# A doubling tree in place of 128 row scans in the last mixer, with experts in pairs, dummies spread over the norms' waits, and attention tails in halves

## The diff under test

- **Last mixer.** The 128 scans go. The recurrence is cut into 8 levels (blocks of 1, 2, 4, ... 128 tokens): at a level, tokens in the odd block of a pair take from those in the even block, by the product of a decay prefix (of the odd token), a suffix (of the even one) and q.k. VectorE grows prefix and suffix from level to level, ScalarE keeps copies of them, TensorE transposes the suffixed sources, multiplies them with the masked q.k pairs and adds each level's weighted part into PSUM. After one softmax for all heads the same 8 levels are gone through again for the values.
- **Last experts.** Four pairs of experts; the weights are spread by matmuls against `ident`, and the outputs are added up in PSUM by TensorE.
- **Attention.** The last group's exponentials, outputs, transposes, division and output projection go by halves (128 tokens); the output projection stands in the attention's stage and the statistics of the next norm are taken in it. Masks of three of the four banks are added before the waits.
- **Norms.** Dummies are paced by the statistics' semaphores; ScalarE's table for the next stage is loaded inside the norm. The statistics of some norms are read from PSUM.
- **Routing.** `max` over 8 values and 6 fillers, `match_replace` and one product, in place of `max`, `max_index`, a cast, four products and a sum.
- **Loads.** A first small group and the input are loaded ahead of the rest; in the first layer's experts the first products come before the routing's end.

```diff
-WARM_NORM, WARM_ADDED, WARM_OF_NORMED = 5, 4, 2
-WARM_PROJECT, WARM_ATTEND, WARM_OUT, WARM_MEAN, WARM_GATE = 4, 2, 1, 3, 8
+WARM_STATS, WARM_VAR, WARM_SD, WARM_ADDED = 3, 2, 2, 6
+WARM_CHOOSE, WARM_PAIRS, WARM_SUMS, WARM_LEVEL = 6, 8, 3, 1
+WARM_WIDE, WARM_FINISH, WARM_SOFT, WARM_BACK = 3, 4, 3, 2
+WARM_PROJECT, WARM_ATTEND, WARM_OUT, WARM_MEAN, WARM_GATE = 3, 2, 1, 3, 8
...
+            sp.dma_start(net.packed["first"][:], net.w_dram["first"]).then_inc(net.landed["first"], 16)
             sp.dma_start(net.X[:], x_d).then_inc(x_landed, 16)
...
-                net.keep_warm(pe, sum(WARM_OF_NORMED if of_normed(s) else WARM_ADDED if steps[s][-1] is not None else WARM_NORM
-                                       for s in range(len(steps))))
+                net.keep_warm(pe, WARM_STATS)
+                for s in range(len(steps)):
+                    pe.wait_ge(var_ready, s + 1)
+                    net.keep_warm(pe, WARM_VAR)
+                    pe.wait_ge(sd_ready, s + 1)
+                    net.keep_warm(pe, WARM_ADDED if steps[s][-1] is not None else WARM_SD)
...
+    def strike():
         for t in range(NT):
-            last = dve.max(sel0[:, t, :], source[:, t, :])
+            last = dve.match_replace(struck[:, t, :], best[:, t, :], ranked[:, t, :], -HIGHEST)
         chain.link(last)
...
+            last_outputs(0)
+            for g in range(LAST):
+                turn_out(g, range(NT))
+            turn_out(LAST, (0,)).then_inc(turned, 1)
+            last_outputs(1)
...
+            if mix is None:
+                project(0)
+                turn_heads(1)
+                project(1)
...
+            def scale_heads(t):
+                dve.wait_ge(turned, t + 1)
+                o = PS[:, TURN[t], :].rearrange("p (h d) -> p h d", h=HEADS)
+                dve.reciprocal(net.orec[:, t, :], o[:, :, HD]).then_inc(rec_ready, 1)
+                dve.wait_ge(rec_ready, t + 1)
+                dve.tensor_tensor(net.V[:, t, :].rearrange("p (h d) -> p h d", d=HD), o[:, :, 0:HD],
+                                  bc(net.orec[:, t, :].unsqueeze(2), [P, HEADS, HD]), ALU.mult).then_inc(scaled if mix is None else written, 1)
...
+            def take_stats(t):
+                dve.wait_ge(projected, t + 1)
+                src = y
+                if dst is not None:
+                    src = dst
+                    dve.tensor_tensor(dst[:, t, :], y[:, t, :], (add if bias is None else net.R)[:, t, :], ALU.add).then_inc(written, 1)
+                    dve.wait_ge(written, t + 1)
+                dve.bn_stats(net.stats[:, t, :], src[:, t, :]).then_inc(stated, 1)
...
+            def turn(l):
+                if l == LAST:
+                    pe.wait_ge(q_mul, LAST)
+                else:
+                    pe.wait_ge(q_saved, l + 1)
+                if l >= 2:
+                    pe.wait_ge(q_taken, l - 1)
+                for hp in range(HP):
+                    src = suffix[:, hp * TOK:hp * TOK + P] if l == LAST else sources[l][:, hp * P:(hp + 1) * P]
+                    ins = pe.transpose(PS[:, 4 + l % 2, hp * P:(hp + 1) * P], src, w["ident"][:])
+                ins.then_inc(q_turned, 1)
+            def cross(l):
+                pe.wait_ge(q_taken, l + 1)
+                if l >= 2:
+                    pe.wait_ge(weighed, l - 1)
+                q_t = by_token[l % 2]
+                for hp in range(HP):
+                    for t in range(1 if l == LAST else NT):
+                        for h2 in range(2):
+                            h = 2 * hp + h2
+                            j, g = h % 4, h // 4
...
+                                rows = slice(M * t, M * t + M)
+                                rhs = low_pairs[rows, j, g, l, :] if l < 4 else high_pairs[rows, j, g, l - 4, :]
+                                ins = pe.matmul(PS[M * h2:M * h2 + M, 2 * (l % 2) + t, hp * M:(hp + 1) * M], q_t[rows, cols], rhs,
+                                                start=True, stop=True, skip_group_check=True)
+                ins.then_inc(crossed, 1)
...
+            def add(l):
+                pe.wait_ge(weighed, l + 1)
+                for i in range(2):
+                    bank, src = PS[:, 6 + i, :], weighted[l % 2][:, i * TOK:(i + 1) * TOK]
...
+                    else:
+                        ins = pe.matmul(odd(bank, l), w["ident"][:], packed(src, l), start=False, stop=False, skip_group_check=True)
+                ins.then_inc(added, 1)
...
+            for l in range(1, LEVELS):
+                if l + 1 < LEVELS:
+                    turn(l + 1)
+                cross(l)
...
+                add(l - 1)
+            add(LAST)
...
+            def save(l):
+                if l:
+                    act.wait_ge(q_mul, l)
+                act.activation(packed(sources[l], l), even(suffix if l else source_all, l), ACT.Identity).then_inc(q_saved, 1)
+                if l:
+                    act.wait_ge(p_mul, l)
+                act.activation(packed(prefixes[l], l), odd(prefix, l), ACT.Identity).then_inc(p_saved, 1)
...
+            def take_turned(l):
+                act.wait_ge(q_turned, l + 1)
+                if l >= 2:
+                    act.wait_ge(crossed, l - 1)
+                act.activation(by_token[l % 2], PS[:, 4 + l % 2, :], ACT.Identity).then_inc(q_taken, 1)
...
+            def grow(l):
+                r = 1 << l
+                p_even, p_odd, q_even = even(prefix, l), odd(prefix, l), even(suffix, l)
+                if l == 0:
+                    dve.wait_ge(suffixed, 1)
+                ends, starts = p_even[:, :, r - 1:r], p_odd[:, :, r - 1:r]
+                if l == LAST - 1:
+                    p_odd, ends, q_even, starts = p_odd[:, 1::2], ends[:, 1::2], q_even[:, 0::2], starts[:, 0::2]
+                shape = list(p_odd.shape)
+                dve.wait_ge(q_saved, l + 1)
+                dve.tensor_tensor(q_even, q_even, bc(starts, shape), ALU.mult).then_inc(q_mul, 1)
+                dve.wait_ge(p_saved, l + 1)
+                dve.wait_ge(q_mul, l + 1)
+                dve.tensor_tensor(p_odd, p_odd, bc(ends, shape), ALU.mult).then_inc(p_mul, 1)
+                dve.wait_ge(p_mul, l + 1)
...
+                    dve.wait_ge(p_saved, l + 1)
+                    src = PS[:, 2 * (l % 2):2 * (l % 2) + NT, 0:TOK].rearrange("p t (s c) -> p s t c", s=HP)
+                    dst, by = (a.rearrange("p (s t c) -> p s t c", s=HP, t=NT) for a in (weighted[l % 2], prefixes[l]))
+                    dve.tensor_tensor(dst, src, by, ALU.mult).then_inc(weighed, 1)
...
+            def values(n):
+                l, kept_n = order[n], kept[n % 2]
+                if acts[n]:
+                    pe.wait_ge(kept_act, sum(acts[:n + 1]))
+                else:
+                    pe.wait_ge(kept_dve, n + 1 - sum(acts[:n + 1]))
+                for g in range(2):
...
+                            else:
+                                rows = slice(M * t, M * t + M)
+                                at = h2 * TOK + hp * M
+                                ins = pe.matmul(odd(to, l), v_by_level[rows, l, h * DK:(h + 1) * DK], packed(kept_n[rows, at:at + M], l),
+                                                start=False, stop=n == LEVELS - 1, skip_group_check=True)
+                ins.then_inc(out_ready, 1)
...
+            def scale_soft(n):
+                l = order[n]
+                dve.wait_ge(slots_ready, NT)
+                dve.wait_ge(returned, n - 1)
...
+                else:
+                    dve.tensor_tensor(packed(scaled_soft[n % 2], l), odd(soft_slots, l), packed(prefixes[l], l), ALU.mult).then_inc(scaled, 1)
...
+            def keep(n):
+                l = order[n]
+                dve.wait_ge(returned, n + 1)
+                if n >= 2:
+                    dve.wait_ge(out_ready, n - 1)
+                src = PS[:, 2 * (n % 2):2 * (n % 2) + 2, 0:TOK].rearrange("p s (n c) -> p s n c", c=M)
+                dst = kept[n % 2][:, 0:2 * TOK].rearrange("p (s n c) -> p s n c", s=2, c=M)
+                m = w["tree_masks"][:, l * M:(l + 1) * M].unsqueeze(1).unsqueeze(1)
+                dve.tensor_tensor(dst, src, bc(m, [P, 2, HP, M]), ALU.mult).then_inc(kept_dve, 1)
...
+            def spread_weights(p):
+                if p >= 1:
+                    pe.wait_ge(x_ready, p)
+                for i in range(2):
+                    for t in range(NT):
+                        ins = pe.matmul(PS[:, SPREAD, i * TOK + t * P:i * TOK + (t + 1) * P], bc(net.cw[:, t, 2 * p + i:2 * p + i + 1], [P, P]), w["ident"][:],
+                                        start=True, stop=True, skip_group_check=True)
+                ins.then_inc(spread, 1)
...
+                for i in range(2):
+                    e, x = 2 * p + i, xT[p % 2][:, i * TOK:(i + 1) * TOK]
+                    pe.matmul(PS[:, UP_A[p % 2], i * TOK:(i + 1) * TOK], net.up_bf[:, e, 0:P], x, start=True, stop=True, skip_group_check=True)
```

(54 more changed lines are left out.)

1198 lines of the change are left out of this document (629 added, 569 removed), and 2 rows, old and new, of the table GROUPS.

## The program it belongs to

```python
x = x + layernorm(mixer(layernorm(x)))        # four times, alternating with
x = x + layernorm(experts(layernorm(x)))      # 8 experts, the top 2 chosen by max/top_k

def l3_attn(x, ...):                          # 256 tokens on a core, 128 channels
    q, k, v = silu(x @ Wq), silu(x @ Wk), x @ Wv
    log_f = log_sigmoid(x @ Wf1 @ Wf2)        # 8 heads x 64 slots
    s = 1 - exp(log_f)
    def step1(hk, t):                         # hk: 16 x 64 for each head
        hk = hk * exp(g_t) + k_t[:, None] * s_t[None, :]
        return hk, q_t @ hk                   # ok: 64 scores for each head and token
    qv = softmax(ok)
    def step2(hv, t):
        hv = hv * exp(g_t)[:, None] + s_t[:, None] * v_t[None, :]
        return hv, qv_t @ hv
    out = ov * sigmoid(x @ Wg1 @ Wg2)
    return (rms over the 16 channels of a head)(out) * norm_w @ Wo

def l3_ffn(x, ...):                           # 8 experts of 176, in bf16, and a shared one
    scores = sigmoid(x @ gate_w.T); sel = top_2(scores + expert_bias)
    for the chosen e: y += bf16(relu(bf16(score_e * x) @ up_e) ** 2) @ down_e
    return y + relu(x @ shared_up) ** 2 @ shared_down
```

## Baseline

| | before |
|---|---|
| time, median of 3 runs | 465.61 us (464.94 to 466.94) |
| profiled execution, its own time | 463.8 us |
| its span (slowest of 8 cores; 457.3 to 462.0) | 462.0 us |
| PE busy (2289 matmuls) | 350.8 us, 76% |
| DVE busy (779) | 269.6 us, 58% |
| ACT busy (345) | 169.0 us, 37% |
| POOL busy (102) | 69.3 us, 15% |
| granted TensorE clock, mean of a core | 0.889 to 0.905 |

### One profiled run, no edit

How to read it: one execution, slowest core, us unless ns; L and a number is a source line. 1 busy time by engine, 2 the same in 40 slices (tenths; PEclk the granted TensorE clock), 3 DMA queues, 4 the chain that set the end, 5 groups by cost and what they waited for, 6 DMA issues and landing times. The chain is left out here.

```text
span 462.0 us, 6642 instructions; the slowest of 8 cores (457.3 to 462.0 us)
## 1 busy us (share of the span) xinstructions
PE 350.8 (76%) x2289; PEld 208.1 (45%) x2289; DVE 269.6 (58%) x779; ACT 169.0 (37%) x345; POOL 69.3 (15%) x102
## 2 busy tenths in 40 slices
PE   0468777767678799788686868549898999895694
PEld 0346635444444599555264443235544444322232
DVE  2367943242463412363535445668999999984453
ACT  3345325452423744424543223296301010111362
POOL 2001100000000200000000000023465665440100
PEclk9979968999899999799997997876999999987655
DMA  8999920000000000000000000000000000000000
GB/s 213 330 337 330 329 86 1 1 0 1 1 1 1 2 0 1 0 1 1 1 2 0 1 1 0 1 1 0 1 1 0 3 0 1 1 1 0 1 1 11
DMA packets 2161, 19.28 MB, mean 42 GB/s; under 512 B 208, under 2 KB 720, under 8 KB 1232
## 3 DMA queue, kind: packets, MB, share of 16 engines
q1 hardware_dynamic: 2128, 18.86, 12.8%
HBM read 18.73 MB, written 0.13 MB: 41 GB/s over the span
## 5 line engine op out<-in xcount | busy, mean ns | idle before, releaser
L262 PE MATMUL PS<-masks 128*128 128x512 bf16 x121 | 37.9, 446 | 11.4 <-PEq L101 9.4
L130 ACT ACT_TABLE_LOAD x29 | 37.2, 1283 | 20.0 <-PEq L101 19.4
L1675 POOL TENSOR_TENSOR big<-big,qk 128x256 f32<-128x256 f32 x53 | 39.4, 744 | 31.3 <-DVE big L1630 24.7
L1047 ACT ACTIVATE big<-PS 128x1536 f32<-128x1536 f32 (+1 forms) x20 | 26.4, 1324 | 39.6 <-PE PS L972 39.6
L1568 PE MATMUL PS<-big,w_l_mixer 128*128 128x256 f32 x128 | 40.7, 400 | 0.3 <-ACT qk L1605 0.3
L1573 PE MATMUL PS<-big,w_l 128*32 128x256 f32 x128 | 40.6, 401 | 0.1
L947 PE MATMUL PS<-masks 128*128 128x256 bf16 (+1 forms) x128 | 21.7, 294 | 11.4 <-DVE qk L1061 6.2
L410 PE MATMUL PS<-w_l_mixer,R 128*128 128x128 f32 x24 | 7.2, 367 | 28.0 <-DVE R L379 17.9
L1057 DVE TENSOR_REDUCE turned<-PS 128x4 f32<-128x512 f32 (+2 forms) x24 | 20.3, 887 | 12.6 <-PE PS L956 12.6
L1598 ACT ACTIVATE qk<-PS 128x256 f32<-128x256 f32 x22 | 8.5, 384 | 46.0 <-DVE big L1625 46.0
L262 PEld LDWEIGHTS PS<-masks 128*128 128x128 bf16 x121 | 12.5, 111 | 28.0 <-issue 19.7
(11 more groups left out here) (312 smaller groups left out, 738.3 us busy)
## 6 DMA issues: line engine op xcount, KB each, us to landing
w_l_up<-in_l_up SPq DMA_DIRECT2D x2, 2048.0 KB, 33.6
w_l_down<-in_l_down SPq DMA_DIRECT2D x2, 2048.0 KB, 39.3
w_l_experts<-in_l_experts SPq DMA_DIRECT2D x1, 3038.0 KB, 14.2
w_l<-in_l SPq DMA_DIRECT2D x1, 2800.5 KB, 54.5
w_l_attend<-in_l_attend SPq DMA_DIRECT2D x1, 1724.0 KB, 22.5
w_l_mixer<-in_l_mixer SPq DMA_DIRECT2D x1, 864.0 KB, 47.5
masks<-in_masks SPq DMA_DIRECT2D x1, 688.0 KB, 17.5
w_l_mixer<-in_l_mixer SPq DMA_DIRECT2D x1, 529.0 KB, 15.3
```

What stands on the lines that cost most here:

```text
L130: act.activation(net.scratch[:, net.tables:net.tables + 1], net.w["eps"][:, 0:1], func)
L262: pe.matmul(self.PS[:, bank, :], self.ident_bf[:], self.mask_bf["spread"][:, 0:512], start=True, stop=True)
L1047: act.activation(ex[g % 2][:, :, 0:cols], PS[:, base:base + 4, 0:cols], ACT.Exp, scale=scale).then_inc(exp_ready, 1)
L1675: pool.tensor_tensor(b_w[m % DEPTH], b_e[m % DEPTH], QV[m // DK % 2], ALU.mult).then_inc(b_prod_pool, 1)
```

## On the chip

New time over old: 0.7887, so faster.

The changed kernel takes 0.7887 of the time before (95% interval 0.7829 to 0.7945), which is 367 us against 465.6 us; the forecast was 394 us, between 376 and 416. The ratio is taken from executions of 366.3 to 369.9 us; the profiled one (372.3 us) is not among them, as two of its cores (2 and 3) have a lower granted clock than the rest and spans of 370.5 and 370.3 us, while the others took 359.9 to 364.7 us. Stretches are therefore read on core 4, with a span of 362.3 us after and 460.7 us before.

A forecast was written before the change was run, and what follows sets the result against it. The prediction took VectorE to set the pace in the last mixer. Gains of 51 (mixer), 7 (last experts), 9 (attentions), 3 (routing) and 4 (load, tables, sums), less 2 for dummies, gave 72 us, so 394 us, between 376 and 416.

The forecast's parts named there:

- the doubling tree: Last mixer: eight levels, passed twice, replace the 118 us stretch with its 128 scans in 67 us, saving 51 us.
- VectorE alone set the pace: Last mixer before the change: VectorE busy 100.58 of 107 us, with 128 scans of about 0.67 us.
- the term for the mixer: Last mixer: 24 + 18 + 15 + 10 us, together 67 us in place of 118, so 51 us gained.
- The first pass: Last mixer: eight levels at about 3 us, chained through TensorE, VectorE and ScalarE, 24 us.
- the projections and pairs: Last mixer: projecting its inputs and forming the q.k pairs, put at 15 us.
- The 0.65 us: Last mixer: one VectorE operation on 512 columns, said to come from doubling a product's 0.40 us.
- five attention tails: End of each attention: halves and statistics taken in place save 1.8 us in each of five, 9 us together.
- The dummies: Filler matmuls on TensorE: 2 us lost where they stand in front of real work at a low clock.
- The last experts: Final expert stage: 23 us at clock 0.50 becomes 16 us with four pairs, so 7 us gained.
- Routing, start, tables and sums left out: Small VectorE operations in three places, 3 us; smaller first load, earlier ScalarE tables and omitted sums, 4 us.
- the small items: Routing's 3 us plus 4 us for the smaller first load, earlier tables and sums left out.
- The feared slow tree: Last mixer: sixteen serial levels at 7.5 us, 145 us instead of 118, kernel 472 us; chance of slower 0.02.

## Looking back

### Why the prediction was wrong

**The main cause was named rightly: the doubling tree.** The kernel took 367 us against 465.6 us before, 98 us less, where 394 us were forecast. With only the 128 scans put back into the changed kernel, it took 0.9257 of the time before in place of 0.7887, so the tree is worth 64 of the 98 us. The last mixer, from the norm ahead of it to the norm behind it, went from 130.6 us to 63.7 us, as its VectorE work went from 114.4 to 43.1 us and its TensorE work from 111.1 to 55.5 us. With the scans back VectorE was busy 114.4 and TensorE 111.6 of 130.1 us again. That VectorE alone set the pace before, as the prediction had it, is likely from its 100.6 busy us of 107 but not shown, since TensorE was busy 99.0 of them.

**The failed step: the term for the mixer was mis-sized by 15 us.** The forecast put 67 us for projections, two passes and the softmax, and so 51 us gained. The trace shows 51.8 us for them, and 66.9 us gained over the whole stretch. All four parts were put too high. The first pass was put at 24 us, 3 us a level, and took 21.3. The second was put at 18 us, 2.2 us a level, and took 13.6, 1.7 us a level. The softmax between them was put at 10 us and took 6.2, the projections and pairs at 15 us and took 10.8; these two were guesses without a row of their own. The first pass was reckoned as a chain through TensorE, VectorE and ScalarE. In the trace the next level's growth is under way while this level's products are multiplied and added, and in the middle of the pass a level repeats every 2.12 us. That is the sum of VectorE's three operations (0.68, 0.69 and 0.69 us) and also of TensorE's work, not the length of the chain; the filling and draining of the pass make up the rest. The 0.65 us that was put for such an operation came near by luck, as it was said to double a product's 0.40 us, which would be 0.80.

**The forecast left the order of the masks out of the attentions, and it was the larger part of what the new attention gave.** It put 9 us for five attention tails. With the old attention in the changed kernel the five took 14.1 us more; with only the masks of all four banks behind the waits, 7.8 us more. So halves and in-place statistics were worth 6.3 us, less than the forecast, and the mask order 7.8 us, which had no term at all. TensorE had been waiting for VectorE's results and then added masks that did not depend on them; its idle time ahead of the 128 mask matmuls was 11.4 us before, 3.0 us after, and 11.9 us with the masks behind the waits again. With three of four banks masked during the wait, each turn is shorter. The attentions that first take the largest score of each row have more such turns and gained more by it (1.9 to 2.4 us against 0.7 and 0.8). The whole kernel lost 20 and 11 us in these two runs, more than the attentions, as the last mixer behind them ran at a lower clock on more cores (67.7 to 74.4 us with the old attention).

**The dummies had the wrong sign.** They were put at 2 us lost in front of real work. With the dummies as before in the changed kernel, the time was 0.8166 of before in place of 0.7887, 13 us more. The first four attentions kept their times; the loss was 1.6 us in the last attention, 9.2 in the last mixer and 5.2 in the last experts of the slowest core. The granted clock of the slowest core fell to 0.81 in the last mixer and 0.68 in the last experts, where the same core had 1.00 and 0.92 in the changed kernel. TensorE's clock fell to its lower level inside the second pass, and there the pass had TensorE busy 4.00, 4.00 and 3.77 of 4 us at 0.50. The Trainium skill says in "TensorE: Matmul & The Clock Gate", section "What's actually happening", that "the default state is throttled, and activity releases the throttle". The traces agree as to the direction: 217 recorded dummies and a mean clock of a core of 0.95 to 0.99 in the changed kernel, 116 and 0.91 to 0.94 with the dummies as before. The forecast named no gain by the clock; it read the last experts at 0.50, and in the changed kernel that stage ran at 0.93. What makes the clock fall on some cores and not on others stays open: in the same second pass one core had TensorE busy 2.86 of 4 us and fell, another 2.69 of 4 us and stayed at 1.00.

**The last experts came as forecast, 7.2 against 7 us, but in part by luck.** The forecast counted shorter chains and named no change of the clock. With the experts one by one the stretch took 30.8 us at a clock of 0.54, with pairs 24.6 us at 0.93, but with pairs at 0.68 still 29.8 us. Most of the gain thus goes with the clock. With pairs and none of the eight dummies inside the stage three cores still took 24.9 to 25.2 us at 0.86 or 0.87. The run with single experts leaves out these dummies too, so it does not tell whether pairs or dummies keep the clock up.

**Routing, start, tables and sums left out** were put at 7 us; the stretches that contain them gained 4.9 us. The start gained 2.7 us, the first experts lost 0.9 us, the two blocks of the second layer's experts gained 2.9 us, and the third experts 0.2 us. These were not taken apart by runs.

**The sum.** Forecast were 72 us, the spans differ by 98.4. The mixer gave 15.9 us more than its term, the attentions 10.4 more (19.4 against 9: 6.3 by the tails, 7.8 by the masks and 5.3 that no run took apart; three of the five stretches had a lower clock before than after on the same core, and the one at 1.00 both times took 26.6 us before and 26.7 us with the old attention put back), the last experts 0.2 more, the small items 2.1 less, and the 2 us for dummies were not lost. The worths of the tree (64 us), the attention (20), the dummies (13) and the pairs (6) add up to 103 us, over the 98, as losses of the clock in the last mixer are in several of them. The feared slow tree, each level in series on three engines at half clock for 7.5 us, did not come: even at a clock of 0.81 the mixer took 73 us.

**What the scans cost.** A scan over 256 elements took 0.67 us where a product took 0.40 us. The Trainium skill says in "DVE: opcode table, instruction layouts, handler registers and perf-mode slots", section "Datapath and trigger behaviour", that the built-in scan program runs at half throughput; the 0.67 against 0.40 us agree with that. From 256 to 512 columns a product went from 0.40 to 0.68 us, so by an estimate on a straight line 256 columns cost 0.28 us above a fixed 0.12 us; the scan's 0.67 us is 0.55 us above it, about twice the 0.28. A level's operation on 512 columns thus costs as much as one scan, and the mixer's stretch has 85 VectorE instructions where it had 250.

### What to carry to other kernels

A linear recurrence that costs one VectorE scan for each key channel can be cut into log2(length) levels of wide products and matmuls; here that halved TensorE's work and cut VectorE's by more than half, and a level cost the busiest engine's work, not the chain's length. Cost a pipelined loop by the busiest engine's sum per turn first, and use the chain only where one turn's output is the next turn's first input. When a change alters how steadily TensorE is fed, work out the price at both levels of its clock; and put work that depends on nothing (masks, first accumulations) ahead of a wait, since a wait that cannot be shortened can still be filled.

### What the runs showed of the hardware that was not expected

- In the second pass of the tree, whose matmuls are mostly small (16 or 64 rows of output, 64 columns), the clock fell on some cores although TensorE was busy 2.86 of 4 us, and stayed at 1.00 on another at 2.69. Once at 0.50 the same pass was busy 4.00 of 4 us and did not get the clock back before the stages behind it. A pass that VectorE fills at full clock (4.00 of 4 us) is filled by TensorE at half clock, and the last mixer then took 68 to 74 us in place of 63.7.
- Small matmuls whose operands and outputs lie in different halves of the partitions were cheap: the sixteen 64x64x64 products in f32 of a level (32 records of 64 columns) took 0.69 us together, while adding the same level with two 256-column matmuls (4 records) took 1.13 us, half the columns in 1.6 times the time.
- A loss in one place can come with another behind it: with the masks behind the waits the attentions lost 7.8 us and the whole kernel 11 us, and the last mixer ran at 0.88 on five cores (two in the changed kernel), though its own instructions were the same and the clock ahead of it was 1.00. What ties the two is not shown.
